# A graph-network, linear-attention and expert kernel: neighbour rows added into stored products by a scatter that accumulates, and experts chosen for four tiles at once

## The chip, the cores and the metric

The kernel runs on one core of a Trainium2 chip. The metric is device time in microseconds (us): the median of several executions. Lower is better. The engines are named as the profile names them: PE (TensorE, matrix products), DVE (VectorE), ACT (ScalarE), POOL (GpSimd) and SP (SyncE, which here only starts DMAs). Each runs its own list of instructions in order, and waits on semaphores that the others raise.

## The reference

`x` is 10000 rows of 512 numbers, with a graph of 2500 edges (`src`, `dst`, sorted by `dst`). After a layernorm the rows go through three graph layers and one linear attention; both results are added to `x`, and a layer of eight experts, two of them chosen per row, is added to that.

```python
def _L0_gnn_ref(x, src, dst, W_self, W_neigh, b):
    deg = jnp.maximum(segment_sum(ones, dst), 1.0)[:, None]
    h = x
    for l in range(3):
        h_neigh = segment_sum(h[src], dst, num_segments=n) / deg
        rst = relu(h @ W_self[l] + h_neigh @ W_neigh[l] + b[l])
        nrm = jnp.sqrt(jnp.sum(rst * rst, axis=-1, keepdims=True))
        h = rst / jnp.maximum(nrm, 1e-12)
    return h
...
# attention: phi(z) = (z@G1 * (z@G2) / 8)**2 per head of 64
out = (phi_q @ (phi_k.T @ v)) / (phi_q @ phi_k.sum() + 1e-6) @ Wp + bp
...
# experts
gate = softmax(xt @ Wg); topv, topi = top_k(gate, 2)
topv = topv / (sum(topv) + 1e-6)
out = sum over e of (gelu(xt @ W1[e] + b1[e]) @ W2[e] + b2[e]) * scores[:, e]
...
xn = _layernorm(x)
x = x + gnn(xn) + mix(xn)
x = x + ffn(_layernorm(x))
```

Only rows that some edge points to have neighbours; they are at most 2500 of 10000.

## The kernel before

A tile is 125 rows (`PT`), a group is four tiles (`J`), and 10000 rows are 80 tiles. All products are made from two parts, a rounded `hi` and a rest `lo`, in three matmuls (`three`, lines 84 to 89). The program is a series of passes with a barrier of all engines between them, and each pass is written by hand as one `body(s, j)` per engine; `tile_steps` (line 68) calls it for every step `s`, the middle of it in a loop. Inside a body, an engine works on several tiles at once, as `n = s + 3` or `m = s - 4` say.

- **Pass a** (`build_pass_a`, 20 groups) normalises the rows (`norm`), makes the self product of layer 0 and stores it in `k.ps[0]` (ACT copies it out of PSUM, line 514), and does the attention's keys and queries.
- **A short pass** (`build_attention_matrix`) makes the 512x512 attention matrix and the lists of edges.
- **Neighbour pass** of layers 0, 1, 2 (`build_neighbours`, names `z_`, 20 tiles of 125 edges). POOL fetches the rows of `h` by index (line 685, `z_got`), ACT makes the `hi` part (716), POOL the `lo` part (694), PE sums the edges of one node within the tile (740, `z_pagg`), DVE adds the carry from the tile before (764, `z_agg`), ACT and DVE split again (724, 777), PE multiplies by `W_neigh` (`z_pz`), and DVE divides by the degree, adds the bias and writes `z_z` (782). SP stores it in `k.z`. In the first of the three, POOL also writes a map from node to edge row (700, `kept_slot_map`), which SP loads into `k.slots` at the end.
- **Layer pass** 1 and 2 (`build_layer`, names `l_`, 80 tiles). ACT writes the bias into `l_zin` (908), POOL fetches the neighbour rows over it by index (855, 860; a row without neighbours keeps the bias), SP loads the stored self product (`l_pin`), DVE adds the two (888, `l_rows`) and sums squares (891), POOL makes the reciprocal norm (869, 871), ACT scales to `l_h` (919), PE turns it (947), ACT and DVE split it (928, 899), PE makes the next self product (`l_pp`), and ACT copies that out (932). SP stores `l_h` and `l_pout`.
- **The last pass** (`build_pass_d`, names `d_`, 80 tiles) does the same fetching and adding for layer 2 on POOL (1201, 1206, 1234), the attention's quotient, the sum `d_x`, the second layernorm and the experts. The choice of two experts of a tile is twelve small DVE operations on 8 numbers per row (lines 1427 to 1509, 3 steps behind `s`), among them `d_chosen` (1472), `d_sh` (1485, 1495, 1498) and `d_rweight`. PE makes per step: turned `qn`, the second expert product (1278 and `three`), `d_b_mix` (1286 and `three`), turned `y`, turned `d_sh` (1305), the first expert product (1315 and `three`).

## Time and profile before

| | us |
|---|---|
| median of 3 runs | 2989.3 (2987.02 to 2992.37) |
| the profiled execution | 2984.5 |
| its span, first to last instruction | 2982.8 |

Stages of the span, with the busy us of each engine:

| stage | us | PE | DVE | ACT | POOL |
|---|---|---|---|---|---|
| pass a | 0 to 1187 | 1150.6 | 545.8 | 404.1 | 477.0 |
| attention matrix | 1187 to 1218 | 14.8 | 12.6 | 8.4 | 0.6 |
| neighbour pass 1 | 1218 to 1323 | 79.0 | 68.8 | 25.2 | 74.6 |
| layer pass 1 | 1323 to 1656 | 281.7 | 161.8 | 192.5 | 219.2 |
| neighbour pass 2 | 1656 to 1752 | 77.1 | 61.2 | 25.3 | 50.2 |
| layer pass 2 | 1752 to 2086 | 281.2 | 162.5 | 191.1 | 220.4 |
| neighbour pass 3 | 2086 to 2184 | 78.6 | 59.2 | 23.2 | 50.0 |
| last pass | 2184 to 2983 | 682.3 | 730.6 | 424.7 | 591.1 |

An engine that is busy for all of a stretch bounds it. Where none is, the waits between them do, and the timeline shows which one ends last.

### The profile page before, as it was taken

What the parts mean: (1) busy time and instruction counts of PE and PEld (TensorE: products, weight loads), DVE (VectorE), ACT (ScalarE), POOL (GpSimd) and SP (SyncE); (2) the same over time, 40 slices, a digit from 0 to 9 for tenths busy, and PEclk for the clock granted to TensorE, in tenths of its full rate; (3) what the DMA queues carried; (4) which work ended last, traced back from release to release, by engine and by line L of the source; (5) the groups of instructions that cost most, each with busy time, mean ns of one, the idle gap of its engine ahead of it and who ended that gap; (6) DMA issues with size and microseconds to landing.
All of it is one profiled execution on the core that took longest, in us unless ns stands there. A gap on an engine that the chain in (4) does not pass through costs nothing. (4 is left out here: it accounts for less than half of the span.)

```text
span 2982.8 us, 50928 instructions
## 1 busy us (share of the span) xinstructions
PE 2645.1 (89%) x13418; PEld 2131.9 (71%) x13418; DVE 1802.5 (60%) x4729; ACT 1294.5 (43%) x2480; POOL 1682.9 (56%) x2004
## 2 busy tenths in 40 slices
PE   6999999999999998579998778898848989899998
PEld 5888888888888887456666656666636666666666
DVE  4544544444454443465555455554649999999997
ACT  3333333333333333226666236665235555555553
POOL 3434433443443442557776547775657777777773
PEclk9999999999999999789999889999879999999999
DMA  4232132122213212537776447775453433333331
GB/s 131 61 94 66 55 96 69 55 75 84 61 56 95 69 55 56 146 103 223 208 209 196 142 133 211 209 205 173 117 125 113 117 115 115 114 114 113 113 114 42
DMA packets 188324, 346.75 MB, mean 116 GB/s; under 512 B 97823, under 2 KB 97887, under 8 KB 185506
## 3 DMA queue, kind: packets, MB, share of 16 engines
q1 hardware_dynamic: 119139, 317.69, 35.4%
q0 software_dynamic: 69120, 28.32, 4.6%
q8 instruction: 26, 0.43, 0.1%
q14 instruction: 39, 0.32, 0.0%
HBM read 215.17 MB, written 179.30 MB: 132 GB/s over the span
## 5 line engine op out<-in xcount | busy, mean ns | idle before, releaser
L556 DVE SCALAR_TENSOR_TENSOR a_ztl<-a_ring,a_zb,a_zth 128x500 fp32r<-128x500 f32 x160 | 116.3, 737 | 349.2 <-ACT a_zth L473 349.2
L87 PE MATMUL l_pp<-w_self_h,l_hth 128*125 128x512 f32 x640 | 269.6, 421 | 60.0 <-DVE l_htl L899 50.6
L860 POOL DMA_INDIRECT l_zin<-kept_z,l_index x160 | 220.7, 1379 | 165.4 <-issue 158.6
L899 DVE TENSOR_TENSOR l_htl<-l_pt,l_hth 128x500 fp32r<-128x500 f32 x160 | 108.5, 678 | 286.9 <-ACT l_hth L928 285.2
L89 PE MATMUL a_ring<-a_xth,a_w_lo 128*128 128x500 f32 x640 | 254.6, 398 | 0.0
L87 PE MATMUL a_ring<-a_xth,a_w_hi 128*128 128x500 f32 x640 | 249.7, 390 | 4.4 <-issue 4.4
L89 PE MATMUL l_pp<-w_self_h,l_htl 128*125 128x512 f32 x640 | 253.4, 396 | 0.0
L88 PE MATMUL l_pp<-w_self_l,l_hth 128*125 128x512 f32 x640 | 253.0, 395 | 0.0
L88 PE MATMUL a_ring<-a_xtl,a_w_hi 128*128 128x500 f32 x640 | 249.4, 390 | 0.0
L568 DVE TENSOR_TENSOR a_half<-a_ring,a_gz 125x256 f32<-125x256 f32 x320 | 135.6, 424 | 165.7 <-ACT a_gz L495 161.1
L473 ACT ACTIVATE a_zth<-a_ring,a_zb 128x500 fp32r<-128x500 f32 x160 | 106.2, 676 | 229.6 <-PE a_ring L89 229.6
L87 PEld LDWEIGHTS l_pp<-w_self_h,l_hth 128*125 128x125 f32 x640 | 119.1, 186 | 117.1 <-DVE l_htl L899 77.2
L87 PE MATMUL a_ring<-a_g_hi,a_zth 128*125 128x256 f32 x640 | 181.3, 283 | 5.4 <-DVE a_half L568 3.1
L89 PE MATMUL a_ring<-a_g_hi,a_ztl 128*125 128x256 f32 x640 | 179.4, 280 | 0.0
L88 PE MATMUL a_ring<-a_g_lo,a_zth 128*125 128x256 f32 x640 | 179.1, 280 | 0.0
L919 ACT ACTIVATE l_h<-l_rows,l_rnorm 125x512 f32<-125x512 f32 x160 | 115.7, 723 | 117.2 <-POOL l_rnorm L871 117.2
L355 POOL TENSOR_SCALAR a_var<-a_mv 125x4 f32<-125x4 f32 x20 | 4.5, 227 | 283.4 <-DVE a_mv L538 283.4
L908 ACT ACTIVATE l_zin<-bias 125x512 f32<-125x512 f32 x160 | 100.5, 632 | 139.8 <-DVE l_rows L888 122.8
L374 POOL CAST a_phh<-a_phk 125x512 fp32r<-125x512 f32 x80 | 49.1, 614 | 194.6 <-ACT a_phk L488 194.6
L1206 POOL DMA_INDIRECT d_zin<-kept_z,d_index x80 | 111.8, 1397 | 83.1 <-issue 81.1
L495 ACT ACTIVATE a_gz<-a_ring 125x256 f32<-125x256 f32 x320 | 122.3, 382 | 80.3 <-PE a_ring L89 76.0
L88 PEld LDWEIGHTS a_ring<-a_xtl,a_w_hi 128*128 128x128 f32 x640 | 121.6, 190 | 27.5
(241 smaller groups left out, 8516.5 us busy)
## 6 DMA issues: line engine op xcount, KB each, us to landing
l_pin<-kept_p SPq DMA_DIRECT2D x80, 448.0 KB
kept_h<-l_h SPq DMA_DIRECT2D x80, 448.0 KB
kept_p<-l_pout SPq DMA_DIRECT2D x80, 448.0 KB
a_x<-in_x SPq DMA_DIRECT2D x20, 896.0 KB
kept_h<-a_xn SPq DMA_DIRECT2D x40, 448.0 KB
kept_p<-a_pout SPq DMA_DIRECT2D x40, 448.0 KB
...
```

The lines of the kernel that those rows point to most:

```text
L87: pe.matmul(out, a_hi, b_hi, start=first, stop=False)
L88: pe.matmul(out, a_hi, b_lo, start=False, stop=False)
L89: return pe.matmul(out, a_lo, b_hi, start=False, stop=last)
L473: act.activation(zt[0][:, m, :], ring[m][:, 0:GT], ACT.Identity, bias=zb[:, i, m:m + 1]).then_inc(done, 1)
L495: act.activation(gz[:, b, :].rearrange("p (a r) -> p a r", a=2), ring[n][0:PT, :].rearrange("p (a m r) -> p a m r", a=2, m=2)[:, :, 0, :], ...
L556: dve.scalar_tensor_tensor(zt[1][:, m, :], ring[m][:, 0:GT], zb[:, i, m:m + 1], zt[0][:, m, :].bitcast(F32), ALU.add, ALU.subtract).then_i ...
L568: dve.tensor_tensor(half[:, j % 2, b * 2 * P:(b + 1) * 2 * P].rearrange("p (a r) -> p a r", a=2), ring[n][0:PT, :].rearrange("p (a m r) -> ...
L860: pool.indirect_dma_start(out=zin[:, j, :], out_offset=None, in_=k.z[:, :], in_offset=bass.IndirectOffsetOnAxis(ap=index[:, j:j + 1], axis=0),
L899: dve.tensor_tensor(ht[1][:, r, :, :].rearrange("p c t -> p (c t)"), pt[r][:, 0:GT], ht[0][:, r, :, :].rearrange("p c t -> p (c t)").bitca ...
L908: act.activation(zin[:, j, :], k.bias[0:PT, l - 1, :], ACT.Copy).then_inc(prefilled, 1)
L919: act.activation(h[:, jn, :], rows[:, jn, :], ACT.Relu, scale=rnorm[:, jn:jn + 1]).then_inc(h_done, 1)
L1206: pool.indirect_dma_start(out=zin[:, j, :], out_offset=None, in_=k.z[:, :], in_offset=bass.IndirectOffsetOnAxis(ap=index[:, j:j + 1], axis=0),
```

## The change

The passes keep their places and their products. What moves:

- The bias of a layer is added where its self product leaves PSUM, by DVE (in pass a and in the layer pass), where ACT copied it before. In pass a, `norm` is cut in two parts and stands between these rows.
- `k.ps[l]` gets `N + E` rows. In the neighbour pass, ACT writes `z_z` (product times the reciprocal degree), and POOL adds its 125 rows into `k.ps[l]` by an indirect DMA with `compute_op=ALU.add`; edge rows that are not the last of their node go to rows above `N`. `k.z`, the slot map and its load are gone. The `lo` part of the fetched rows moves from POOL to DVE. `z_z` has two buffers, before and now.
- The layer pass and the last pass read `l_pin` and `d_pin` as whole sums: ACT's bias writes, POOL's index copies and gathers, and the sums on DVE (layer pass) and POOL (last pass) are gone. The next `l_pin` is loaded once `l_h` is made, which is one step later than before.
- In the last pass the highest value, its distance and the indices are still found tile by tile, and everything after that is done in one go for four tiles. Second expert product and output therefore stand 8 steps behind `s`, 4 before; the loop's body has 8 steps, 4 before. ACT's gelu writes straight into `d_sh`.

```diff
@@ build_neighbours, gpsimd
-                n = s + 2
-                if ok(n):
-                    pool.wait_ge(split_hi, n + 1)
-                    need(pool, sum_full, n - 1)
-                    pool.tensor_tensor(split[1][:, j % 2, :], got[:, n, :], split[0][:, j % 2, :].bitcast(F32), ALU.subtract).then_inc(split_lo, 1)
                 n = s + AHEAD + 2
                 if ok(n) and n >= AHEAD:
                     gather(n)
-                n = s + 3
-                if l == 0 and ok(n):
-                    pool.indirect_dma_start(out=k.slot_map[:, :], in_offset=None, in_=k.slot_rows[:, n, 1:2],
-                                            out_offset=bass.IndirectOffsetOnAxis(ap=k.slot_rows[:, n, 0:1], axis=0)).then_inc(slot_out, 16)
+                n, q = s, j % 2
+                if ok(n):
+                    pool.wait_ge(z_done, n + 1)
+                    pool.indirect_dma_start(out=k.ps[l][:, :], in_offset=None, in_=z[:, q, :], compute_op=ALU.add,
+                                            out_offset=bass.IndirectOffsetOnAxis(ap=k.rows[:, n:n + 1], axis=0)).then_inc(z_out[q], 16)
@@ build_neighbours, scalar
+                q = j % 2
+                if ok(s):
+                    act.wait_ge(z_full, s + 1)
+                    need(act, z_out[q], 16 * ((s - q) // 2))
+                    act.activation(z[:, q, :], pz[q][0:PT, :], ACT.Identity, scale=k.rdeg[:, s:s + 1]).then_inc(z_done, 1)
@@ build_neighbours, vector
                 if ok(m):
+                    dve.wait_ge(split_hi, m + 1)
+                    need(dve, sum_full, m - 1)
+                    dve.tensor_tensor(split[1][:, q, :], got[:, m, :], split[0][:, q, :].bitcast(F32), ALU.subtract).then_inc(split_lo, 1)
...
-                    dve.scalar_tensor_tensor(z[:, q, :], pz[q][0:PT, :], k.rdeg[:, bass.ds(s, 1)], k.bias[0:PT, l, :], ALU.mult, ALU.add).then_inc(z_done, 1)
@@ build_layer, sync
-                if ok(n) and jn % 2 == 1 and ok(n + J):
-                    sp.wait_ge(sum_done, n + 1)
-                    load_pair(sp, pin, k.ps[l - 1], group(n, jn) + 1, jn - 1, p_in[jn // 2])
...
                     sp.wait_ge(h_done, n + 1)
+                    if ok(n + J):
+                        load_pair(sp, pin, k.ps[l - 1], group(n, jn) + 1, jn - 1, p_in[jn // 2])
@@ build_layer, vector
-                    dve.wait_ge(z_in[jn], 16 * (group(n, jn) + 1))
-                    dve.tensor_tensor(rows[:, jn, :], pin[:, jn, :], zin[:, jn, :], ALU.add).then_inc(sum_done, 1)
-                    dve.scalar_tensor_tensor(junk[:, :], rows[:, jn, :], 0.0, rows[:, jn, :], ALU.max, ALU.mult,
+                    dve.scalar_tensor_tensor(junk[:, jn % 2, :], pin[:, jn, :], 0.0, pin[:, jn, :], ALU.max, ALU.mult,
                                              accum_out=ss[:, jn:jn + 1]).then_inc(ss_done, 1)
...
+                    dve.wait_ge(p_full, s + 1)
+                    dve.tensor_tensor(pout[:, j, :], pp[j % 2][0:PT, :], k.bias[0:PT, l, :], ALU.add).then_inc(p_done, 1)
@@ build_layer, scalar
-                act.activation(zin[:, j, :], k.bias[0:PT, l - 1, :], ACT.Copy).then_inc(prefilled, 1)
...
-                    act.activation(pout[:, j, :], pp[j % 2][0:PT, :], ACT.Copy).then_inc(p_done, 1)
@@ build_pass_d, gpsimd
-                    pool.tensor_tensor(pin[:, jn, :], pin[:, jn, :], zin[:, jn, :], ALU.add).then_inc(sum_done, 1)
```

**POOL, neighbour pass 1.** The first edge tiles; `z_got` is the fetch, `kept_slot_map` the node map, `z_splitl` the `lo` part, `kept_p` the stored self product.

```order
119 L685 DMA z_got<-kept_h,src 125x512 x8
120 L700 DMA kept_slot_map<-slot_rows 12500x1
121 L694 TENSOR_TENSOR z_splitl<-z_got,z_splith 125x512
122 L685 DMA z_got<-kept_h,src 125x512
123 L700 DMA kept_slot_map<-slot_rows 12500x1
124 L694 TENSOR_TENSOR z_splitl<-z_got,z_splith 125x512
```

```order
118 L682 DMA z_got<-kept_h,src 125x512 x11
119 L692 DMA kept_p<-z_z,rows 12500x512
120 L682 DMA z_got<-kept_h,src 125x512
121 L692 DMA kept_p<-z_z,rows 12500x512
122 L682 DMA z_got<-kept_h,src 125x512
```

Before, the first `lo` part stood behind eight fetches. Now none is on POOL, and each accumulating scatter stands behind the fetch of a tile ten further on.

**ACT, two steps of the layer pass**, before (`l_zin` the bias, `l_h` the scaled rows, `l_hth` their `hi` part, `l_pout` the next self product) and now:

```order
215 L908 ACTIVATE l_zin<-bias 125x512
216 L919 ACTIVATE l_h<-l_rows,l_rnorm 125x512
217 L928 ACTIVATE l_hth<-l_pt 128x500
218 L932 ACTIVATE l_pout<-l_pp 125x512
219 L59 REGISTER_ALU
220 L908 ACTIVATE l_zin<-bias 125x512
221 L59 ISA
222 L919 ACTIVATE l_h<-l_rows,l_rnorm 125x512
223 L928 ACTIVATE l_hth<-l_pt 128x500
224 L932 ACTIVATE l_pout<-l_pp 125x512
```

```order
214 L887 ACTIVATE l_h<-l_pin,l_rnorm 125x512
215 L896 ACTIVATE l_hth<-l_pt 128x500
216 L883 REGISTER_ALU
217 L887 ACTIVATE l_h<-l_pin,l_rnorm 125x512
218 L896 ACTIVATE l_hth<-l_pt 128x500
```

Four operations per tile became two. `l_pout` now stands last in DVE's step, behind `l_junk` and `l_htl`.

**DVE, the last pass**, before (from `d_qn` to `d_weight` of one step), and now in a step in which no choice is made:

```order
728 L1450 TENSOR_TENSOR d_qn<-d_qin,d_rden 125x512
729 L1454 TENSOR_SCALAR d_is_first<-d_expert,d_top_f 125x8
730 L1456 RECIPROCAL d_gap_inv<-d_gap_low 125x8
731 L1463 SCALAR_TENSOR_TENSOR d_shift<-d_mv,d_rstd 125x1
732 L1469 TENSOR_REDUCE d_den<-d_weighted 125x8
733 L1472 SCALAR_TENSOR_TENSOR d_chosen<-d_expert,d_top_f,d_is_first 125x8
734 L1474 SCALAR_TENSOR_TENSOR d_ex,d_ex_sum<-d_th,d_gap_inv 125x8
735 L1479 TENSOR_TENSOR d_qtl<-d_b_tq,d_qth 128x500
736 L1485 SCALAR_TENSOR_TENSOR d_sh,d_top_sum<-d_ex,d_chosen 125x8
737 L1492 SCALAR_TENSOR_TENSOR d_res<-d_b_w,d_rweight,d_x 125x512
738 L1495 COPY d_sh<-d_sh 125x2x8
739 L1498 TENSOR_TENSOR d_sh<-d_act_hid,d_sh 125x256
```

```order
779 L1400 TENSOR_TENSOR d_qn<-d_qin,d_rden 125x512
780 L1413 SCALAR_TENSOR_TENSOR d_shift<-d_mv,d_rstd 125x1
781 L1419 TENSOR_REDUCE d_den<-d_weighted 125x8
782 L1428 TENSOR_TENSOR d_qtl<-d_b_tq,d_qth 128x500
783 L1438 SCALAR_TENSOR_TENSOR d_res<-d_b_w,d_rweight,d_x 125x512
784 L1444 TENSOR_SCALAR d_den_eps<-d_den 125x8
785 L1454 RECIPROCAL d_rden<-d_den_eps 125x8
786 L1460 TENSOR_TENSOR d_x<-d_b_mix,d_xh 125x512
787 L1462 BN_STATS d_stat<-d_x 125x6
788 L1473 TENSOR_TENSOR d_st_lo<-d_b_ts,d_st 128x250
789 L1475 TENSOR_TENSOR d_st<-d_b_ts,d_st 32x125
```

The operations of the choice are gone from three steps of four. In the fourth, three of them stand between `d_stat` and `d_st_lo`:

```order
811 L1460 TENSOR_TENSOR d_x<-d_b_mix,d_xh 125x512
812 L1462 BN_STATS d_stat<-d_x 125x6
813 L1465 TENSOR_REDUCE d_ex_sum<-d_ex 125x4
814 L1467 COPY d_sh<-d_sh 125x4x2x8
815 L1469 TENSOR_REDUCE d_top_sum<-d_sh 125x4
816 L1473 TENSOR_TENSOR d_st_lo<-d_b_ts,d_st 128x250
817 L1475 TENSOR_TENSOR d_st<-d_b_ts,d_st 32x125
```

`d_st_lo` is what PE's next second expert product waits for.

## Rows read from the trace of the kernel before

**Rows 1.** Busy us of each engine by stretch (us), PE clock, share of DMA engines, GB/s
```profile
core 0: us, PE busy (x) PEld busy (x) DVE busy (x) ACT busy (x) POOL busy (x), PEclk, DMA share, GB/s
300.00:600.00 300.00, 299.42 (x1583) 255.53 (x1582) 141.20 (x303) 100.15 (x202) 121.40 (x124) 1.00 0.23 68
1400.00:1600.00 200.00, 180.54 (x825) 135.37 (x826) 103.24 (x208) 123.25 (x206) 141.61 (x208) 1.00 0.72 209
1700.00:1740.00 40.00, 40.00 (x219) 33.79 (x218) 31.80 (x87) 13.19 (x24) 17.91 (x14) 1.00 0.31 95
2604.00:2937.00 333.00, 300.70 (x1578) 230.22 (x1577) 324.97 (x1080) 185.55 (x390) 259.76 (x318) 1.00 0.36 108
2941.50:2957.40 15.90, 15.90 (x85) 12.40 (x84) 12.32 (x51) 5.00 (x11) 2.84 (x5) 1.00 0.11 33
```

**Rows 2.** Timeline of neighbour pass 2: start us, us, engine, line, output, input, count
```profile
1656.50 1.33 POOL L685 DMA_INDIRECT z_got<-kept_h,src  x1 [16.33 <-issue]
...
1661.98 0.63 ACT L716 ACTIVATE z_splith<-z_got 125x512 fp32r<-125x512 f32 x1 [10.60 <-DMA z_got<-kept_h,src]
...
1668.46 1.27 POOL L694 TENSOR_TENSOR z_splitl<-z_got,z_splith 125x512 fp32r<-125x512 f32 x1
...
1678.98 0.75 DVE L782 SCALAR_TENSOR_TENSOR z_z<-z_pz,rdeg,bias 125x512 f32<-125x512 f32 x1 [1.27 <-PE z_pz L89]
...
1748.44 0.75 DVE L782 SCALAR_TENSOR_TENSOR z_z<-z_pz,rdeg,bias 125x512 f32<-125x512 f32 x1 [1.43 <-PE z_pz L89]
...
1752.75 1.60 SPq L106 DMA_DIRECT2D l_pin<-kept_p  x4
```

**Rows 3.** Line 782 in neighbour pass 1: ns min/median/max, first and last start
```profile
L782 DVE SCALAR_TENSOR_TENSOR z_z<-z_pz,rdeg,bias x20: 736/750/751, 1244.7 to 1317.8; 125x512 f32<-125x512 f32 x20
```

**Rows 4.** Line 685, neighbour pass 2: its DMAs, us from issue to landing
```profile
DMA to landing us min/median/max: 5.4/5.7/5.9
```

**Rows 5.** Timeline of layer pass 1, and line 899 of that pass
```profile
1323.63 11.62 SPq L106 DMA_DIRECT2D l_pin<-kept_p  x6
...
1340.65 0.68 DVE L899 TENSOR_TENSOR l_htl<-l_pt,l_hth 128x500 fp32r<-128x500 f32 x1 [3.47 <-ACT l_hth L928]
...
1641.40 0.59 PE L947 MATMUL l_pt<-ident,l_h 125*128 125x125 f32 x4
...
1644.60 0.59 PE L947 MATMUL l_pt<-ident,l_h 125*128 125x125 f32 x4
...
L899 DVE TENSOR_TENSOR l_htl<-l_pt,l_hth x80: 671/679/681, 1340.6 to 1645.9; 128x500 fp32r<-128x500 f32 x80
```

**Rows 6.** Waits of layer pass 1, 1350:1630: total us, times, longest
```profile
ACT l_h L919 <- POOL l_rnorm L871: 52.6, 72, 2.1
```

**Rows 7.** Groups by line and shape, 2300:2900: busy us, mean ns, idle before
```profile
L1472 DVE SCALAR_TENSOR_TENSOR d_chosen<-d_expert,d_top_f,d_is_first 125x8 f32<-125x8 f32 x65 | 66.0, 1016 | 0.0
...
L1485 DVE SCALAR_TENSOR_TENSOR d_sh<-d_ex,d_chosen 125x8 f32<-125x8 f32 x64 | 43.0, 672 | 0.0
...
L1234 POOL TENSOR_TENSOR d_pin<-d_pin,d_zin 125x512 f32<-125x512 f32 x65 | 84.0, 1292 | 0.0
```

**Rows 8.** Timeline of the last pass
```profile
2196.91 1.27 POOL L1249 TENSOR_TENSOR d_weighted<-d_qin,ksum 125x512 f32<-125x512 f32 x1
...
2210.39 0.79 PE L1286 MATMUL d_b_mix<-d_bp,d_one 64*125 64x512 f32 x1
...
2254.87 0.49 PE L1286 MATMUL d_b_mix<-d_bp,d_one 64*125 64x512 f32 x1
...
2935.15 0.50 PE L1286 MATMUL d_b_mix<-d_bp,d_one 64*125 64x512 f32 x1
...
2943.33 0.50 PE L1286 MATMUL d_b_mix<-d_bp,d_one 64*125 64x512 f32 x1
...
2943.70 0.22 DVE L1472 SCALAR_TENSOR_TENSOR d_chosen<-d_expert,d_top_f,d_is_first 125x8 f32<-125x8 f32 x1
...
2951.06 0.49 PE L1286 MATMUL d_b_mix<-d_bp,d_one 64*125 64x512 f32 x1
```

More of the change, by code:

```diff
@@ L65, in alone, with tile_steps @@
     eng.sem_inc(waited, 1)
-def tile_steps(eng, body, first, end, groups, peeled=2):
-    for s in range(first, peeled * J):
-        body(s, s % J)
+def tile_steps(eng, body, first, end, groups, peeled=2, per=J):
+    for s in range(first, peeled * per):
+        body(s, s % per)
     with eng.Fori(peeled, groups - peeled) as g:
-        for j in range(J):
-            body(g * J + j, j)
-    for s in range((groups - peeled) * J, end):
-        body(s, s % J)
+        for j in range(per):
+            body(g * per + j, j)
+    for s in range((groups - peeled) * per, end):
+        body(s, s % per)
 def slot2(j):
@@ L509, in body @@
                     wt.split_hi(act, WQ)
-                for j in range(J):
-                    act.wait_ge(p1_full, J * g + j + 1)
-                    if j % 2 == 0:
-                        need(act, p_out[j // 2], 32 * g)
-                    act.activation(pout[:, j, :], ring[j][0:PT, :], ACT.Copy).then_inc(p1_done, 1)
                 sketch(g, 0)
@@ L527, in _, with bias_rows, norm_stats @@
         def _(dve):
-            def norm(g):
+            def bias_rows(g, j0):
+                for j in range(j0, j0 + 2):
+                    dve.wait_ge(p1_full, J * g + j + 1)
+                    if j % 2 == 0:
+                        need(dve, p_out[j // 2], 32 * g)
+                    dve.tensor_tensor(pout[:, j, :], ring[j][0:PT, :], k.bias[0:PT, 0, :], ALU.add).then_inc(p1_done, 1)
+            def norm_stats(g):
                 dve.wait_ge(x_in, 32 * (g + 1))
@@ L538, in norm @@
                 dve.bn_aggr(mv[:, J - 1, :], stat[:, J - 1, :]).then_inc(aggr, 1)
+            def norm(g):
                 dve.wait_ge(rstd_done, g + 1)
@@ L871, in body @@
                     pool.tensor_tensor(rnorm[:, jn:jn + 1], floor[:, jn:jn + 1], k.minus_half[0:PT, 0:1], ALU.pow).then_inc(rnorm_done, 1)
-                if ok(s + 6) and not (isinstance(s, int) and s + 6 < J):
-                    gather(s + 6, (j + 6) % J)
-            for j in range(J):
-                gather(j, j)
             steps(pool, body)
@@ L1174, in body @@
                     load_pair(sp, pin, k.ps[2], group(n, jn) + 1, jn - 1, p_in[jn // 2])
-                n = s - 4
-                if ok(n) and j % 2 == 1:
+                n, jn = s - U, j % J
+                if ok(n) and jn % 2 == 1:
                     sp.wait_ge(res_done, n + 1)
                     alone(sp, w.sp_waited)
-                    store_pair(sp, out, res, group(n, j), j - 1, o_out[j // 2])
+                    store_pair(sp, out, res, group(n, jn), jn - 1, o_out[jn // 2])
             steps(sp, body)
@@ L1245, in body @@
                 if ok(n):
[L1246 removed]
+                    pool.wait_ge(q_in[j % J // 2], 32 * (group(n, j % J) + 1))
                     need(pool, den_done, 2 * (n - 2) + 1)
[L1249 to L1254 removed]
+                    pool.tensor_tensor(weighted[:, j % 2, :], qin[:, j % J, :], k.ksum[:, :], ALU.mult).then_inc(weighted_done, 1)
             steps(pool, body)
@@ L1323, in _ @@
         def _(act):
-            def prefill(n, j):
-                need(act, sum_done, n - J + 1)
-                act.activation(zin[:, j, :], k.bias[0:PT, 2, :], ACT.Copy).then_inc(prefilled, 1)
-            for j in range(J):
-                prefill(j, j)
             act.activation(bp[:, :], k.bp[0:2 * S, :], ACT.Copy).then_inc(w_hi, 1)
@@ L1432, in body @@
                     alone(dve, w.dve_waited)
-                    dve.max_index(top_i[:, :], top[:, :], b_w1[0:PT, FE:FG]).then_inc(index_found, 1)
+                    dve.max_index(top_i[:, jn, :], top[:, jn, :], b_w1[0:PT, FE:FG]).then_inc(index_found, 1)
+                gate = ok(n) and jn % J == J - 1
+                last, done = n - (J - 1), SCORE // J * (n - (J - 1))
+                four = slice(jn - (J - 1), jn + 1)
+                wide = [PT, J, NE]
                 m = s - 2
```

251 lines of the change are left out of this document (106 added, 145 removed).

## The prediction

> **What bounds the kernel now.** I read first which engine is busy for all of a stretch, then the distances between tiles, then what ends the waits. In pass a PE is busy 299.4 of 300 us [rows 1], and its own work sets 40% of the span. In the middle of a neighbour pass it is busy 40.00 of 40 us. In a layer pass it is busy 180.5 of 200, in the last pass 300.7 of 333; there DVE has 325 of 333. So whatever the change takes from other engines is worth only what PE waits for today, and the question in each pass is how far down PE's own work lets the distance between tiles go.
>
> Two tails show that floor, because there the work that the change removes has ended already. In the last two tiles of the layer pass ACT has no more `l_zin` to write and POOL fetches nothing: the turned tiles on PE start at 1641.40 and 1644.60, 3.20 us apart, where `l_htl` comes 80 times between 1340.6 and 1645.9, every 3.86 us [rows 5]. At the end of the last pass POOL has run out of tiles: the product `d_b_mix` starts at 2935.15 and 2943.33, 8.18 us apart, and PE is busy 15.90 of 15.90 us [rows 1, 8], with the old choice of experts still on DVE. Between tile 4 (2254.87) and tile 77 (2935.15) the distance is 680.3/73 = 9.32 us [rows 8].
>
> **Pass a.** ACT loses four copies a group, DVE gets four additions of about 0.75 us (the like of line 782 [rows 3]). DVE is busy 141 of 300 us [rows 1], so it has room: 3 us more per group of 59. The two additions that now stand behind `norm` could keep PE from reusing two PSUM banks; norm's three microseconds end before PE has filled the fourth bank. 0, with 3 us either way for the first group, where DVE waits for its first load. The attention matrix loses 0.2 us.
>
> **Neighbour passes.** Today the first `lo` part starts at 1668.46, 12.0 us after the first fetch, because eight fetches stand ahead of it on POOL, though ACT had its part begun at 1661.98 [rows 2]. On DVE it can start at about 1662.7, and the first `z_z` comes some 7 us earlier, less what PE's low clock at a start costs; that hides nothing else, since the fetches (5.7 us to landing, one every 1.5) stay ahead of PE. From there PE is the bound: 19 distances between `z_z` in 69.5 us, 3.66 each [rows 2], so moving work between the others gains nothing more. DVE gets 0.69 for 0.75 us, ACT 0.7. Pass 1 gains more: it took 73.1 us for its 19 [rows 3], held up by the node map's DMAs on POOL (+3.6), and 1.5 at its end, where SP loads the map. That is 7 x 3 + 3.6 + 1.5 = 26 us, and 3 more for pass 1's slower start: 29.
>
> Against this stands the one operation that the trace doesn't show, **the accumulating scatter**. From below it costs what the plain store costs: `z_z` ends at 1749.2 and the next pass begins at 1752.75, 3.6 us [rows 2]. From above it is a fetch of 125 rows and a write as long as it, with a second issue of 1.3 us: 2 x 5.7 + 1.3 = 12.7 us [rows 4]. I take 7, nearest to the fetch, which moves as many rows by the same kind of instruction. It enters twice. At the end of each pass: 3 x (7 - 3.6) = 10 us. And in the loop: `z_z` has two buffers, so a step can't be shorter than (L + 0.8)/2; at L = 7 that is 3.9 in place of 3.66, 60 steps x 0.25 = 15 us. Up to L = 6.5 it is nothing; beyond, each us costs 33. Sum of the neighbour passes at 7: -29 + 25 = **-4 us**. Who waits: behind the scatter on POOL stands the fetch of a tile ten further, so nobody; behind ACT's wait for the buffer stand the `hi` parts, and PE behind those.
>
> By the Trainium skill (DMA: Bandwidth & Descriptors, on how many engines a DMA uses) a DMA goes to the largest number up to 16 that divides its rows, 5 for 125 rows; the plain stores are cut in 112 and 13 rows and avoid it. Collectives: The Full Stack, on CCE, adds that an accumulating descriptor is read-read-write. The fetch of 125 rows has the same count, and 5.7 us, so the rule is in that row already; with the second read it would be an estimate of 7 to 8 us, and the sum 30 us higher at the upper end.
>
> **Layer passes.** Per tile ACT does four operations of 0.6 to 0.7 us and waits for POOL's norm 52.6 us over 72 tiles [rows 6]: 2.6 + 0.7 and the waits for DVE make the 3.86, and PE waits for `l_htl` at the end of it. Now ACT has two operations, POOL two small ones without a fetch before them, and DVE has `l_junk` 0.7, `l_htl` 0.68 and `l_pout` 0.7, 2.1 us. The bound is PE, with 3.20 at its floor. The loads have to keep up: 3 x 0.256 MB per tile is 233 MB/ms at 3.3 us, where 209 take a share of 0.72 [rows 1], so 0.80. The load of `l_pin` is issued a step later, and has some 8 us in place of 11. I take 3.3: 79 x (3.86 - 3.30) = 44.5 us. At the start, 17.0 us pass from the first load (1323.63) to `l_htl` (1340.65) [rows 5]; without four fetches on POOL the chain is load 5, squares 0.8, norm 1, `l_h` 0.7, turn 1.1, two parts 1.3: 9.9, so 7 less. Two passes: 2 x 51.5 = **-103 us**.
>
> **Last pass.** DVE spends 1.02 us on `d_chosen` and 0.67 on `d_sh`, both on 8 numbers a row [rows 7]; with POOL idle `d_chosen` takes 0.22 [rows 8]. So it waits there for POOL's long operations, of which the `d_pin` sum (1.29 us [rows 7]) goes. This is the exclusive port of the Trainium skill (SBUF — State Buffer, The single rule): a DVE operation with two SBUF inputs blocks against a POOL operation that reads SBUF; the trace agrees. DVE's busy time per tile in steady state is 325/333 x 9.25 = 9.0. The choice is 3.7 us of it by its rows, waits included; thirteen operations per four tiles come back, at 0.15 to 0.2 and with one or two such waits, some 4 us: 1 per tile. Left: about 7, below PE's 8.18. The choice still bunches: in one step of four DVE is 3 to 4 us longer, with about 1 us of room, and `d_st_lo`, for which PE waits, stands last. That costs PE 0.4 to 1.2 us per four tiles. I take 8.35 per tile: 73 x (9.32 - 8.35) = 71 us. Tiles 4 to 7 now have no second expert product yet, 7 matmuls and 3 turns of about 0.25 and 0.1 us (3.20 for 12 and 4): 4 x 2.1 = 8.5 us. At the front, the first `d_weighted` at 2196.91 stood behind four fetches [rows 8]; 8 us earlier, and the first four tiles, 44.5 us, lose 8 more with POOL's fetches. At the end, the four steps more: from the last `d_b_mix` (2951.06) to the end of the span (2982.8) there are 28 us for four steps; four more with the second product alone are about half of it each, +13. Sum: -71 - 8.5 - 8 - 8 + 13 = **-82 us**.
>
> **Sum.** 0 - 4 - 103 - 82 = -189: 2984.5 - 189 = 2795.5 for the profiled execution, and on the median of 2989.3 **2800 us**.
>
> **Rivals.**
> - *DVE stays the bound in the last pass.* The waits for POOL don't go but move to `d_qn`, `d_sh` and the copies, and a tile takes 8.9: 73 x 0.55 = +40, 2840. For it: POOL keeps two operations of 1.3 us per tile, and the copy (line 1495) is of the kind that waits. Against: the 8.18 of the tail held with the whole old choice.
> - *The loads bound the layer pass.* At 3.6 us per tile the two passes gain 0.3 x 158 = 47 less: 2847. For it the later load and a share of 0.8; against, that PE's wait rows name no DMA today.
> - *The scatter is slow.* Each step waits half a scatter. The gain of 189 is used up at L = 7 + 189/33 = 12.7 us, just the upper end of my rows; at L = 20 it is +430, 3230 us. For it: it is unseen, and adds to HBM rows that it must read first. Against: 125 rows of 2 KB are fetched in 5.7.
> - *The fetch was never on the path*, and the passes keep 3.86 and 9.32, since other waits close in: only the starts change, 2970. The two tails speak against it.
> - *All floors are reached*, 3.20, 8.18 and L below 6.5: 189 + 16 + 12 + 20: 2750.
>
> **Chances.** Forecast (2770 to 2825) 0.58; DVE in the last pass 0.14; loads 0.10; scatter between 8 and 12.7 us 0.06, slower than that 0.04; nothing closes 0.02; all floors 0.06. The range takes in the floors, both middle rivals and a scatter of 9 us: 2750 to 2868. A measurement of this kernel can tell about 0.2% (6 us) from no change. Faster by more 0.95, within 0.01, slower 0.04.
>
> **What the profile after would show.** Right, if: `z_splitl` on DVE starts some 7 us after the first fetch; `z_z` follows every 3.7 to 3.9 us; `l_htl` every 3.3; `d_b_mix` every 8.2 to 8.5 with PE busy over 97% and the three-input DVE operations near 0.2 us; one step in four with a short PE wait for `d_st`. Wrong, if ACT's `z_z` waits for the scatter for most of its time (slow scatter), if `l_junk` waits for `l_pin` (loads), or if DVE is busy over 97% in the last pass.

## The result, and the profile after

The changed kernel takes 2875.8 us (median of three executions, 2873.57 to 2880.05), where the kernel before took 2988.16: ratio 0.9622, 95% interval 0.9605 to 0.964. A fourth execution, the one that was profiled, took 9146 us with PE's products some three times as long throughout, and tells nothing of the change; counting it, the median is the 2877.94 that the expectation of the next run starts from. The change makes the kernel 112 us faster. That is 76 us slower than the forecast of 2800; the range ended at 2868.

The rows of after come from another execution of the same kernel (2867.39 us, span 2865.6), the first of the experiments. Of the miss they show 72 us, the difference of the spans against the forecast's -189.

| stage | before | after | difference | forecast |
|---|---|---|---|---|
| pass a and matrix | 1219.2 | 1216.8 | -2.4 | 0 |
| neighbour passes | 104.5 + 96.2 + 97.7 | 126.4 + 127.0 + 125.7 | +80.7 | -4 |
| layer passes | 332.9 + 334.0 | 273.4 + 274.4 | -119.1 | -103 |
| last pass | 798.3 | 722.0 | -76.2 | -82 |
| span | 2982.8 | 2865.6 | -117.2 | -189 |

Three of the four terms came out near their forecast (the layer passes 16 us better, the last pass 6 us worse), and more than the whole miss stands in the neighbour passes, which missed by 85 us. The busy times by stretch, for [rows 1] (layer pass, neighbour pass 2, last pass):

```profile
1400.00:1600.00 200.00, 200.00 (x997) 162.60 (x996) 120.34 (x255) 83.08 (x128) 50.04 (x126) 1.00 0.76 237
1640.00:1730.00 90.00, 74.47 (x350) 58.91 (x349) 49.92 (x137) 31.82 (x55) 46.41 (x27) 0.92 0.48 78
2300.00:2633.00 333.00, 324.77 (x1722) 251.39 (x1721) 317.64 (x835) 178.69 (x362) 168.37 (x236) 1.00 0.39 122
```

In the layer pass PE is now busy 200.00 of 200 us, in the last pass 97.5%. In the neighbour pass, where it was busy 40.00 of 40, it is busy 74 of 90. The first fetch of neighbour pass 2 starts at 1616.47; its last scatter in the timeline (for [rows 2]):

```profile
1732.13 2.00 POOL L692 DMA_INDIRECT kept_p<-z_z,rows  x1 [2.78 <-ACT z_z L722]
```

and the line of `z_z` on ACT in that pass, with what ended the idle time before it:

```profile
L722 ACT ACTIVATE z_z<-z_pz,rdeg x20: 687/688/691, 1636.1 to 1731.0; 125x512 f32<-125x512 f32 x20
its engine sat idle before it (us, times) until:
  DMA kept_p<-z_z,rows: 55.2, 18
```

From 1636.1 to 1731.0 there are 19 distances, 4.99 us each, where it was 3.66. Before 18 of the 20 `z_z` ACT waits for a scatter to land, 55.2 us in all. The scatter itself, over all three passes:

```profile
L692 POOL DMA_INDIRECT kept_p<-z_z,rows x60: 1971/1992/2376, 1237.1 to 2131.5; - x60
...
DMA to landing us min/median/max: 8.4/8.7/10.1
```

It lands 8.7 us after its issue, where I took 7; and its issue alone holds POOL for 1.99 us, where that of a fetch takes 1.2.

### The profile page after: what moved, and what is told of

Read it like the earlier page. It is cut to its first block and busy times, and to the rows that moved or that the text cites. A ratio compares the mean times of both kernels' runs of the same rounds, so it can differ in the third digit from the quotient of the medians.

```text
span 9144.7 us, 46597 instructions
## 1 busy us (share of the span) xinstructions
PE 8985.4 (98%) x13418; PEld 5444.8 (60%) x13418; DVE 1678.2 (18%) x4108; ACT 1085.6 (12%) x2000; POOL 1133.2 (12%) x1423
## 5 line engine op out<-in xcount | busy, mean ns | idle before, releaser
L87 PE MATMUL l_pp<-w_self_h,l_hth 128*125 128x512 f32 x640 | 741.2, 1158 | 0.0
L87 PE MATMUL a_ring<-a_xth,a_w_hi 128*128 128x500 f32 x640 | 716.4, 1119 | 3.7 <-issue 3.7
L89 PE MATMUL a_ring<-a_xth,a_w_lo 128*128 128x500 f32 x640 | 716.4, 1119 | 0.0
L88 PE MATMUL a_ring<-a_xtl,a_w_hi 128*128 128x500 f32 x640 | 716.3, 1119 | 0.0
L88 PE MATMUL l_pp<-w_self_l,l_hth 128*125 128x512 f32 x640 | 700.3, 1094 | 0.0
L89 PE MATMUL l_pp<-w_self_h,l_htl 128*125 128x512 f32 x640 | 700.3, 1094 | 0.0
L88 PE MATMUL a_ring<-a_w_lo,a_xth 128*125 128x512 f32 x320 | 370.1, 1157 | 0.0
L87 PE MATMUL a_ring<-a_w_hi,a_xth 128*125 128x512 f32 x320 | 369.7, 1155 | 0.0
L89 PE MATMUL a_ring<-a_w_hi,a_xtl 128*125 128x512 f32 x320 | 369.3, 1154 | 0.0
L89 PE MATMUL acc<-a_xsh,a_phl 125*128 125x512 f32 x320 | 360.3, 1126 | 0.0
```

Source lines behind the costliest of these rows:

```text
L87: pe.matmul(out, a_hi, b_hi, start=first, stop=False)
L88: pe.matmul(out, a_hi, b_lo, start=False, stop=False)
L89: return pe.matmul(out, a_lo, b_hi, start=False, stop=last)
```

## The experiments

Each kernel is the changed kernel with one edit, save the last three, each of which starts from the row above it. Each was timed beside its own runs of the kernel before, so the ratio compares best from row to row. In the code, `...` marks what is left out: the lines that follow from the ones shown, such as semaphores and sizes.

| run | us | ratio to before (95%) |
|---|---|---|
| unaltered, once more | 2867.39 | one execution |
| plain store | 2786.52 | 0.9333 (0.9318 to 0.9349) |
| four `z_z` buffers | 2799.89 | 0.9384 (0.9368 to 0.94) |
| 112 rows | 2781.11 | one execution |
| ACT's work put back, layer pass (no bias for layers 1 and 2) | 2895.45 | one execution |
| POOL's work put back, layer pass | 2986.55 | one execution |
| POOL's sum put back, last pass | 2890.52 | 0.9682 (0.9663 to 0.9701) |
| choice tile by tile | 2905.49 | 0.972 (0.9704 to 0.9736) |
| 128 rows | 2781.42 | 0.9318 (0.9302 to 0.9333) |
| 128 rows also fetched, four buffers | 2776.93 | 0.9301 (0.9286 to 0.9317) |
| the same, `d_is_first` later | 2768.79 | 0.9263 (0.9246 to 0.9279) |
| the same, sums last | 2768.46 | 0.9269 (0.9252 to 0.9285) |

### The changed kernel once more, and the plain store

> The changed kernel once more, unaltered, to read where the 78 us between forecast (2800) and measurement (2878) stand. Theory A, the accumulating scatter is slower than the 7 us taken: it then lands after about 7 + 78/33 = 9.4 us, ACT's z_z waits for it in every step of the neighbour passes, z_z follows every 5.1 us in place of 3.9, and the three passes take about 100 us each; the layer passes stand at 3.3 us per tile and the last pass at 8.35. Theory B, the last pass keeps DVE as its bound: d_b_mix every 8.9 us or more, about 40 us of the 78, and the neighbour passes stand at 95 us. Theory C, the layer passes: l_htl every 3.7 us or more, again about 50 us.

Theory A holds: a scatter lands after 8.7 us (9.4 expected), `z_z` follows every 4.99 (5.1), the layer passes stand at their forecast or better and the last pass near it. Only its "about 100 us each" is off: 19 distances of 5.1 alone are 97, and with start and end the passes take 126, 127 and 126. B and C fall.

```diff
-                    pool.indirect_dma_start(out=k.ps[l][:, :], in_offset=None, in_=z[:, q, :], compute_op=ALU.add,
+                    pool.indirect_dma_start(out=k.ps[l][:, :], in_offset=None, in_=z[:, q, :],
```

> Leaves out the addition: the same indirect DMA with the same indices and the same 125 rows, but it overwrites the stored rows. Theory A in the form that the reading of the old rows costs: the plain indirect write lands in 6 us or less, z_z follows every 3.7 us, and the whole time falls by 50 to 80 us, to about 2810. Rival, that it is the 125 rows on few engines or the fixed price of an indirect DMA and not the addition: the time falls by less than 15 us. Rival, that the scatter is not on the path (B or C of the run before): within 6 us of the changed kernel.

The plain store's line:

```profile
L692 POOL DMA_INDIRECT kept_p<-z_z,rows x60: 1188/1204/1217, 1239.2 to 2050.2; - x60
...
DMA to landing us min/median/max: 4.9/5.3/5.7
```

5.3 us to landing and 1.20 of issue. The passes take 97.4, 98.4 and 96.1 us, and the whole is 81 us shorter than the changed kernel's 2867.39, just above the 50 to 80 expected. The three passes take 291.9 in place of 379.1: with 125 rows, adding costs 87 us there. But even with this scatter they are only 6.5 us shorter than before (298.4), since PE's 3.66 holds and their ends got longer.

### Latency or throughput: four buffers

```diff
-        z = w.sb("z", [PT, 2, D])
+        z = w.sb("z", [PT, J, D])
...
-                    need(act, z_out[q], 16 * ((s - q) // 2))
+                    need(act, z_out[j], 16 * ((s - j) // J))
```

> z_z gets four buffers in place of two, nothing else. Theory 1, a scatter of 8.7 us costs as latency: several can be under way, so with four buffers ACT no longer waits for it, and POOL becomes the bound of the neighbour step, fetch 1.24 + accumulating scatter 1.99 + two gaps of 0.3 = 3.83 us while fetches last, 3.66 after. z_z then follows every 3.7 to 3.85 us in place of 4.99, and the whole falls by 57 x 1.15 to 1.3 = 65 to 75 us, to about 2800. Theory 2, the accumulating scatters pass one after the other through a resource that takes about 5 us for each: the distance stays at 4.9 to 5.0, their time from issue to landing grows to 15 us or more, and the whole stays within 10 us of 2867.

```profile
L692 POOL DMA_INDIRECT kept_p<-z_z,rows x60: 1971/1996/2699, 1236.1 to 2056.9; - x60
...
DMA to landing us min/median/max: 8.1/9.3/11.2
```

Theory 1, and the whole falls by 67 us where it said 65 to 75. The scatters overlap, two or three under way at a time: each lands after 9.3 us, yet nobody waits for one, and `z_z` stands 3.66 apart again. While fetches last POOL lags, since it can issue a pair (1.99 + 1.24 + two gaps of 0.3 us) only every 3.83; once they have ended it catches up. The end of a pass stays long, 14.9 us from the start of the last `z_z` to the next pass in pass 2 (1679.8 to 1694.7), since the last scatter takes 11.2 us to land. Sum of the three passes 305.3 in place of 379.1.

### How the rows divide: 112 and 128

```diff
-                    pool.indirect_dma_start(out=k.ps[l][:, :], in_offset=None, in_=z[:, q, :], compute_op=ALU.add,
-                                            out_offset=bass.IndirectOffsetOnAxis(ap=k.rows[:, n:n + 1], axis=0)).then_inc(z_out[q], 16)
+                    pool.indirect_dma_start(out=k.ps[l][:, :], in_offset=None, in_=z[0:112, q, :], compute_op=ALU.add,
+                                            out_offset=bass.IndirectOffsetOnAxis(ap=k.rows[0:112, n:n + 1], axis=0)).then_inc(z_out[q], 16)
```

> Each accumulating scatter takes the first 112 rows of a tile; the addition of the last 13 is left out. If the time of a scatter hangs on how its rows divide among the 16 engines (125 rows on 5, 112 on 16, by DMA: Bandwidth & Descriptors of the Trainium skill), it lands after 6 us or less and the z_z distance falls to 3.7, the whole to about 2795. If each row costs the same wherever it goes, 10% fewer rows give 8.0 to 8.7 us and a distance of 4.6 to 5.0, the whole 2845 to 2867.

```profile
L692 POOL DMA_INDIRECT kept_p<-z_z,rows x60: 1459/1499/1582, 1239.0 to 2049.6; - x60
...
DMA to landing us min/median/max: 4.3/4.5/6.3
```

A tenth fewer rows, and half the time: 4.5 us in place of 8.7, 1.50 of issue in place of 1.99. That can't be the number of rows by itself. The kernel with nothing left out (`P` is 128; the three rows more are zeros, for spare rows of their own at the end of `k.ps`):

```diff
-        z = w.sb("z", [PT, 2, D])
+        z = w.sb("z", [P, 2, D])
...
-    k.ps = [dram(f"p{l}", [N + E, D]) for l in range(3)]
+    k.ps = [dram(f"p{l}", [N + E + 3 * T, D]) for l in range(3)]
...
+            pool.iota(k.rows[:, :], pattern=[[3, T]], base=N + E - PT, channel_multiplier=1).then_inc(set_done, 1)
...
+            dve.memset(z[96:P, :, :], 0.0).then_inc(carry_zero, 1)
```

> Nothing is left out: each tile of 125 edge rows is scattered as 128, the three rows more being zeros that are added to spare rows at the end; z_z keeps two buffers. If the time hangs on how the rows divide among the engines (128 on 16), a scatter lands after 4.5 to 5 us as with 112 rows, the z_z distance is 3.7, and the whole is 2780 to 2790. If 112 rows were only fewer rows, or 128 make more packets, it lands after 8 us or more and the whole stays at 2860 to 2870.

```profile
L693 POOL DMA_INDIRECT kept_p<-z_z,rows x60: 1533/1556/1644, 1237.3 to 2047.7; - x60
...
DMA to landing us min/median/max: 4.7/5.0/6.7
```

Three rows more, and 5.0 us in place of 8.7. The four cases side by side: 125 rows added 8.7, 125 stored 5.3, 112 added 4.5, 128 added 5.0. Neither the addition nor the number of rows is slow by itself; adding with 125 is. The DMA view tells what differs. Its lines for 100 us of neighbour pass 2 in the changed kernel, for 50 us of it with the plain store, and for 50 us with 128 rows for scatter and fetch (packets of POOL's queue; the counts of the two kinds of DMA and their us to landing):

```profile
DMA packets 10172, 7.49 MB, mean 75 GB/s; under 512 B 7092, under 2 KB 7092, under 8 KB 10169
...
q0 software_dynamic: 10169, 7.46, 47.0%
...
kept_p<-z_z,rows POOLq DMA_INDIRECT x19, 8.8
z_got<-kept_h,src POOLq DMA_INDIRECT x9, 7.0
```

```profile
q0 software_dynamic: 4695, 5.45, 39.7%
...
kept_p<-z_z,rows POOLq DMA_INDIRECT x14, 5.3
z_got<-kept_h,src POOLq DMA_INDIRECT x7, 5.7
```

```profile
q0 software_dynamic: 2461, 5.20, 69.8%
...
kept_p<-z_z,rows POOLq DMA_INDIRECT x14, 4.9
z_got<-kept_h,src POOLq DMA_INDIRECT x6, 4.5
```

With 128 rows a DMA is 2461/20 = 123 packets, on the average of 14 scatters and 6 fetches. With 125 rows a plain one is 4695/21 = 224, most of them under 512 bytes, and an added one (10169 - 9 x 224)/19 = 429. By the Trainium skill (DMA: Bandwidth & Descriptors, How many engines (k)) 125 rows go to 5 engines and 128 to 16. The traces agree, in the times and in the share of the 16 engines that is busy while a single scatter moves its rows: 125 rows plain (1679.5 to 1681.5), 125 added (1738 to 1739.5), 128 added (1680.9 to 1682.2).

```profile
q0 software_dynamic: 52, 0.19, 30.5%
```

```profile
q0 software_dynamic: 45, 0.09, 33.4%
```

```profile
q0 software_dynamic: 88, 0.18, 90.6%
```

These are 4.9, 5.3 and 14.5 engines of 16 (112 rows: 91.1%). The same lines tell what the addition does. A packet holds nearly 4 KB in the plain store and 2 KB in the added ones, but takes much the same time, 0.19, 0.18 and 0.21 us (share x 16 x stretch / packets). So per byte the added rows take about twice as long, and on a third of the engines that weighs three times as much: at these rates 256 KB are 2.7, 4.3 and 1.8 us of the 5.3, 8.7 and 5.0 to landing, an estimate from the three lines. What the small packets are for, and how fast a plain store of 128 rows would be, no run here shows.

`k.src` and the fetches get 128 rows too, and `z` four buffers as above:

```diff
-        got = w.sb("got", [PT, T, D])
+        got = w.sb("got", [P, T, D])
...
```

> 128 rows for the scatters and for the fetches (5.7 to 7 us with 125 rows), and four buffers of z_z. If the rule holds for fetches too they land after about 4.5 us, each of the three passes starts 1 us earlier, and the issue of each DMA on POOL gets shorter; the loop is PE's at 3.66 already, so four buffers bring nothing on top: 2775 to 2790, within 10 us of the kernel with 128-row scatters alone. If four buffers still matter (POOL's issues bunch), 15 us or more below it.

As expected. Fetches of 128 rows land after 4.5 us (7.0 in the changed kernel), at 0.95 us of issue for 1.21 while nothing else runs. The passes take 95.9, 95.5 and 94.0, and the whole is 4.5 us shorter. The ratios differ by 0.17%, which their intervals don't quite tell apart; the spans say 4.3 us of it is in these passes.

### The layer pass: ACT or POOL

```diff
@@ scalar
+                if ok(s + 7):
...
+                    act.activation(zin[:, (j + 7) % J, :], k.bias[0:PT, l - 1, :], ACT.Copy).then_inc(prefilled, 1)
...
+                    act.activation(pout[:, j, :], pp[j % 2][0:PT, :], ACT.Copy).then_inc(p_done, 1)
@@ vector
-                    dve.tensor_tensor(pout[:, j, :], pp[j % 2][0:PT, :], k.bias[0:PT, l, :], ALU.add).then_inc(p_done, 1)
```

> In the layer passes ACT gets its four operations back: a bias write into an unused tile, and l_pout copied by ACT in place of DVE's addition, so the bias of layers 1 and 2 is left out there. POOL stays without fetches. If ACT's work made the 3.86 us per tile of before (four operations of 0.6 to 0.7 in a chain with its waits), the distance of l_htl goes from 3.21 back to 3.7 to 3.9 and the whole rises by about 160 x 0.55 = 90 us. If POOL's fetches made it, it stays at 3.2 to 3.3, within 15 us.

```diff
@@ gpsimd
+                pool.tensor_copy(index[:, j:j + 1], k.src[:, j:j + 1]).then_inc(index_done, 1)
...
+                pool.indirect_dma_start(out=zin[:, j, :], out_offset=None, in_=k.hs[l - 1][:, :],
+                                        in_offset=bass.IndirectOffsetOnAxis(ap=index[:, j:j + 1], axis=0),
+                                        bounds_check=E - 1, oob_is_err=False).then_inc(z_in[j], 16)
```

> In the layer passes POOL gets its index copy and one fetch per tile back (into an unused tile that nobody waits for); ACT keeps two operations. If POOL's fetches delayed the norm and so l_h, the distance of l_htl rises from 3.21 to 3.5 or more, 50 us or more over both passes. If ACT was the cause it stays within 0.1, the starts grow by 3 to 6 us each, and the whole by 10 to 25.

The line of `l_htl` in layer pass 1, with ACT's work put back, and with POOL's:

```profile
L872 DVE TENSOR_TENSOR l_htl<-l_pt,l_hth x80: 668/679/681, 1354.5 to 1608.8; 128x500 fp32r<-128x500 f32 x80
```

```profile
L890 DVE TENSOR_TENSOR l_htl<-l_pt,l_hth x80: 672/679/680, 1359.5 to 1664.4; 128x500 fp32r<-128x500 f32 x80
```

254.3/79 = 3.22 us against 304.9/79 = 3.86: with four operations on ACT the pass keeps its new pace, with one fetch on POOL it is back at the old one to the hundredth. (The first run is 28 us slower than the changed kernel all the same: 23 of it is the last pass, which it doesn't touch. There DVE pauses five times ahead of `d_sh`, 17.9 us in all, in which it waits for nothing that the profile shows; the changed kernel has no such pause, and the granted clock reads 0.97 in stretches of 100 us in which it was 1.00. Away from these pauses a tile takes the same 8.49 us. What they are stays open.) POOL in the kernel before shows why, in the timeline of two tiles:

```profile
1449.72 1.37 POOL L860 DMA_INDIRECT l_zin<-kept_z,l_index  x1 [1.00 <-issue]
1451.13 0.25 POOL L869 TENSOR_SCALAR l_floor<-l_ss 125x1 f32<-125x1 f32 x1
1451.46 0.86 POOL L871 TENSOR_TENSOR l_rnorm<-l_floor,minus_half 125x1 f32<-125x1 f32 x1
1452.29 0.18 POOL L855 COPY l_index<-slots 125x1 int32 x1
1453.47 1.38 POOL L860 DMA_INDIRECT l_zin<-kept_z,l_index  x1 [1.00 <-issue]
...
1457.35 1.37 POOL L860 DMA_INDIRECT l_zin<-kept_z,l_index  x1 [1.00 <-issue]
```

From fetch to fetch 3.75 and 3.88 us, with nothing waited for: 1.38 of issue, 0.25 and 0.9 of norm, 0.18 of copy, and 1.00 us before the fetch that stands as "issue". That last us is in no busy time; POOL's 141.6 of 200 us [rows 1] hid an engine with no room at all. With the fetch put back, the same us stands ahead of it again (1.02 to 1.05).

### The last pass: POOL's sum or the gathered choice

```diff
@@ gpsimd
+                    pool.tensor_tensor(extra[:, :], pin[:, jn, :], k.ksum[:, :], ALU.add).then_inc(extra_done, 1)
```

> In the last pass POOL does one more addition of 125x512 per tile (1.3 us, into an unused tile), as the d_pin sum was before; the choice stays gathered. If the exclusion between POOL's long operations and DVE's matters, DVE's busy time per tile grows by about 0.5 to 1 us, the distance of d_b_mix goes from 8.45 to 8.8 to 9.2, and the whole rises by 30 to 60 us. If the waits of DVE only hid in idle time, the distance stays within 0.1 and the whole within 8 us.

For the other run `build_pass_d` is that of the kernel before without its bias writes, index copies, fetches and sum.

> The last pass of before (choice of experts tile by tile, second product 4 steps behind), on the whole sums: without the bias write, the index copy, the fetch and the d_pin sum. If the end of POOL's sum and fetch is what freed DVE, the distance is 8.4 to 8.7 and the whole within 20 us of the changed kernel. If the gathering of the choice is what did it, the distance is 9.0 to 9.3, and the whole is 50 to 65 us slower than the changed kernel. I expect a part of each: 8.8 us, +30.

`d_b_mix` of the changed kernel, of POOL's sum put back, and of the choice tile by tile:

```profile
L1223 PE MATMUL d_b_mix<-d_bp,d_one x80: 460/496/787, 2161.0 to 2824.8; 64*125 64x512 f32 x80
```

```profile
L1232 PE MATMUL d_b_mix<-d_bp,d_one x80: 461/496/787, 2162.6 to 2844.5; 64*125 64x512 f32 x80
```

```profile
L1220 PE MATMUL d_b_mix<-d_bp,d_one x80: 461/497/787, 2170.0 to 2872.6; 64*125 64x512 f32 x80
```

8.40, 8.63 and 8.89 us a tile over the whole pass. With POOL's sum the step that is long, one in four, takes 10.55 us for 9.37 (medians), and the others hardly change. The pass takes 722, 743 and 752 us, and 798 in the kernel before: taking POOL's operations (and ACT's bias writes) away alone is worth 46 us, gathering the choice another 30. Both were needed; and with the sum put back on POOL, 21 of the 76 go. That is less than the 30 to 60 us expected of it on the whole, where it cost 18 by the ratios (0.9682 for 0.9622). The choice tile by tile cost 29 by the ratios, as expected.

### Where DVE waits for POOL

DVE's groups in the last pass of the changed kernel, 2300 to 2700 (busy us, mean ns):

```profile
L1413 DVE SCALAR_TENSOR_TENSOR d_shift<-d_mv,d_rstd 125x1 f32<-125x1 f32 x48 | 39.3, 820 | 0.0
...
L1405 DVE TENSOR_TENSOR d_is_second<-d_expert,d_top_f 125x32 f32<-125x32 f32 x12 | 15.8, 1316 | 0.0
L1405 DVE TENSOR_TENSOR d_is_first<-d_expert,d_top_f 125x32 f32<-125x32 f32 x12 | 15.5, 1290 | 0.0
...
L1424 DVE TENSOR_TENSOR d_chosen<-d_is_first,d_is_second 125x32 f32<-125x32 f32 x12 | 2.2, 179 | 0.0
```

`d_is_first` has 32 numbers a row and takes 1290 ns, as long as POOL's sum of 512; `d_chosen`, which was 1016 [rows 7], takes 179 with as many numbers. So what is long isn't an operation but a place in the step. The timeline shows what it waits for, in a step without a choice:

```profile
2453.07 1.40 POOL L1184 TENSOR_TENSOR d_xh<-d_xin,d_h 125x512 f32<-125x512 f32 x1
...
2453.22 1.26 DVE L1413 SCALAR_TENSOR_TENSOR d_shift<-d_mv,d_rstd 125x1 f32<-125x1 f32 x1
...
2454.41 0.67 DVE L1419 TENSOR_REDUCE d_den<-d_weighted 125x8 f32<-125x512 f32 x1
...
2454.43 1.30 POOL L1191 TENSOR_TENSOR d_weighted<-d_qin,ksum 125x512 f32<-125x512 f32 x1
```

`d_shift`, one number a row, starts 0.15 us after POOL's `d_xh` and ends with it, at 2454.48 for 2454.47. It takes 1.25 us or 0.15 and nothing between, and each of its 28 long ones from 2300 to 2700 ends with an operation of POOL. This is the exclusive port that the forecast took from the Trainium skill (SBUF — State Buffer, The single rule), and the trace agrees. Not every operation pays: `d_den`, with one input, runs beside `d_weighted` at the 0.67 us that it always takes. But `d_den_eps`, with one input of 8 numbers, does pay: with POOL's sum put back it takes 718 ns on the mean, 283 without.

```profile
L1453 DVE TENSOR_SCALAR d_den_eps<-d_den 125x8 f32<-125x8 f32 x45 | 32.3, 718 | 0.0
```

The next edit starts from the kernel with 128 rows for both and four buffers, and moves the two `is` operations behind `d_res`, and `d_chosen` behind `d_den_eps`:

```diff
-                if gate:
-                    dve.wait_ge(score_step, done + 1)
-                    for which, of in ((0, is_first), (1, is_second)):
...
                     dve.scalar_tensor_tensor(res[:, jm, :], b_w2[0:PT, :], rweight[:, j:j + 1], x2[:, j, :], ALU.mult, ALU.add).then_inc(res_done, 1)
+                if gate:
+                    dve.wait_ge(score_step, done + 1)
+                    for which, of in ((0, is_first), (1, is_second)):
...
```

> The kernel with 128 rows and four z_z buffers; in the last pass d_is_first and d_is_second (1.29 and 1.32 us each in the changed kernel, on 32 numbers a row) and d_chosen move some ten operations later, to where POOL has no long operation left in its step. If they are long because they wait for POOL's d_xh and d_weighted, they fall to 0.2 to 0.4 us each, the one step in four goes from 9.29 to about 8.3, and the whole falls by 19 x 0.8 to 1.0 = 15 to 20 us, to 2757 to 2762. If they are long in themselves (their operands are stretched over 4 x 8), they keep 1.3 and the whole stays within 4 us of 2777. If the wait only goes over to d_shift and d_den, they are short and the step stays above 9: within 5 us.

```profile
L1412 DVE SCALAR_TENSOR_TENSOR d_shift<-d_mv,d_rstd 125x1 f32<-125x1 f32 x48 | 53.6, 1117 | 0.0
...
L1439 DVE TENSOR_TENSOR d_is_second<-d_expert,d_top_f 125x32 f32<-125x32 f32 x12 | 2.1, 177 | 0.0
...
L1439 DVE TENSOR_TENSOR d_is_first<-d_expert,d_top_f 125x32 f32<-125x32 f32 x12 | 2.1, 173 | 0.0
```

Between the two theories: the `is` operations are short, 173 to 177 ns, so they had waited; but `d_shift` goes from 841 (in the kernel that this one starts from) to 1117 on the mean of all steps, 4 x 0.28 = 1.1 us per four tiles, half of the 2.25 that the two had lost. The step of four goes from 9.36 to 8.91. Gained: 0.9301 to 0.9263, 8 us by the medians and 11 by the ratios, where 15 to 20 had been expected if the wait went away and 5 if it only moved; the spans put 6.4 in the last pass.

The last run starts from this one and moves three operations from ahead of `d_st_lo` to the end of the step:

```diff
-                if gate:
-                    need(dve, weighed, last)
-                    dve.tensor_reduce(ex_sum[:, :], ex[:, :, :], AX.X, ALU.add).then_inc(score_step, 1)
...
                     dve.bn_aggr(mv[:, j % 2, :], stat[:, :]).then_inc(aggr, 1)
+                if gate:
+                    need(dve, weighed, last)
+                    dve.tensor_reduce(ex_sum[:, :], ex[:, :, :], AX.X, ALU.add).then_inc(score_step, 1)
...
```

> The run before, and d_ex_sum, the copy in d_sh and d_top_sum move from ahead of d_st_lo to the end of the step. If PE's wait for d_st in one step of four is these three operations (0.17 to 0.18 us each), it loses 0.4 us there: 5 to 8 us less than the run before. If the three only delay the next step's d_sh instead, no difference (within 3 us).

PE's wait for `d_st`, over 400 us of each:

```profile
PE d_b_w L87 <- DVE d_st L1479: 5.5, 12, 0.5
```

```profile
PE d_b_w L87 <- DVE d_st L1472: 2.1, 12, 0.2
```

It falls from 5.5 to 2.1, by 0.28 us each of the 12 times where 0.4 was expected, and PE is busy 397.9 of 400. The 5 to 8 us don't come: 0.9269 against 0.9263. The two traces differ by 3.0 us in the last pass (715.8 and 712.8); whether that much is gained can't be told from the times.

## Why the prediction was wrong, and where it was right

**The failing step** is the size of the accumulating scatter, "I take 7, nearest to the fetch". It is 8.7, and the neighbour passes, forecast at -4 us, came to +80.7. Their three parts:

| three passes together | forecast | measured |
|---|---|---|
| first fetch to first `z_z` | -24 | -15.2 |
| 19 distances | +11 | +71.0 |
| last `z_z` to the next pass | +8.5 | +24.9 |

The mechanism was the forecast's own: two buffers, half a scatter per step, 33 us for each us. Put 8.7 in its formula and the loop costs 60 x (4.75 - 3.66) = 65 less the node map's 3.6, some 61 us; measured 71, since a buffer's round is 8.7 plus ACT's 0.7 and 0.6 of waking up POOL and ACT, where the formula had 0.8 for both. The end is 3 x 5.1 = 15 less the map's 1.5 in the formula, and 25 measured. The formula put L in place of the whole 3.6 us between the last `z_z` and the next pass. But the last scatter starts 0.4 us after that `z_z`, lands late (10.1, 8.8 and 9.5 us in the three passes), and from its landing to the next pass's first load another 2.5 us go by, in all three. So of the 76 us missed in the loop and at the end 55 are L itself (50 and 5), and 21 the two short sums around it. With L alone put right the forecast would have been about 2855. The chance of 0.06 for a scatter between 8 and 12.7 was too low for a number with bounds of 3.6 and 12.7, and the range's upper end, "a scatter of 9 us", was priced by the formula alone, 2868.

How it came to be taken at 7 is told in the text itself: the rule of the Trainium skill (DMA: Bandwidth & Descriptors, How many engines (k)) was set aside because "the rule is in that row already", the fetch's 5.7. That was half right. The cost of 125 rows for a plain DMA is in that row (5.3 to 5.7 us with 125 rows), but its cost for an accumulating one isn't: there 125 rows cost 3.7 us over 128. The estimate that stood aside, "with the second read it would be an estimate of 7 to 8 us, and the sum 30 us higher at the upper end", was nearer, if still low.

**The starts** gained 5.1 a pass for 7 and 3 more in pass 1. The forecast's own rows allowed 5.8 (1668.46 to 1662.7), less the low clock, and it took 7. In pass 2 `z_splitl` starts 7.7 us after the first fetch, 12.0 before; from there more of PE's first products run at the lower clock, 1.2 GHz (0.66 granted over 1610 to 1640), and the first `z_z` is 3 us earlier in pass 2, 6 in the two others. How much of the rest the clock explains, no run here separates. **Pass a** -2.4, within its 3.

**Layer passes**: -119 for -103. The distance is 253.3/79 = 3.21 where I took 3.3, the floor that the tail had shown; the start is 9.2 us for 9.9. The DMAs held: 237 GB/s at a share of 0.76, forecast 233 and 0.80, so the rival that loads bound the pass falls. But the reason given was wrong: "Per tile ACT does four operations ... and waits for POOL's norm" put the load on ACT. ACT's wait for the norm was the sign of POOL's own round of 3.86. That the number came out near is luck: the change took both away at once.

**Last pass**: -76 for -82. Its front gave 21.9 (8.4 to the first `d_b_mix`, 13.5 in the first four tiles, for 16), the distance from tile 4 to 77 went to 8.45, 63.4 us for 71 + 8.5, and the end cost 9.1 for 13 (the time after the last `d_b_mix` had been 31.7 us, where the forecast reckoned with 28). The errors of 6, 16 and 4 us cancel in part, which is luck. The 16 are two terms: the loop stands at 8.49 where 8.35 was taken, and tiles 4 to 7, at 7.74, gave 3 us where 8.5 was taken. The timeline shows the pattern that was forecast, one step in four 1.1 us longer (9.29 us, then 8.20):

```profile
2783.18 0.50 PE L1223 MATMUL d_b_mix<-d_bp,d_one 64*125 64x512 f32 x1
...
2792.47 0.50 PE L1223 MATMUL d_b_mix<-d_bp,d_one 64*125 64x512 f32 x1
...
2800.67 0.50 PE L1223 MATMUL d_b_mix<-d_bp,d_one 64*125 64x512 f32 x1
```

and so does PE's wait in 400 us:

```profile
PE d_b_w L87 <- DVE d_st L1475: 9.0, 12, 0.8
```

It waits 12 times, 0.75 us each. Wrong was that the three-input operations would all fall to 0.2: `d_shift` took over the wait, 820 ns, and one tile in four the `is` operations. The rival of DVE staying the bound falls, with PE at 97.5% and DVE at 95.4%.
